# Attention kernel: the four search banks handed over in two pairs

**Profiler page.** How to read it: one execution, slowest core, us unless ns; L and a number is a source line. 1 busy time by engine, 2 the same in 40 slices (tenths; PEclk the granted TensorE clock), 3 DMA queues, 4 the chain that set the end, 5 groups by cost and what they waited for, 6 DMA issues and landing times.

```text
span 2818.2 us, 54512 instructions
## 1 busy us (share of the span) xinstructions
PE 2577.2 (91%) x19401; PEld 1143.0 (41%) x19424; DVE 1656.0 (59%) x1340; ACT 1552.7 (55%) x2830; POOL 1054.0 (37%) x654
## 2 busy tenths in 40 slices
PE   3899999999996999999999999999999999796785
PEld 1344444444442444444444444444344344342232
DVE  6633443544454676776776766766767667562433
ACT  3422222222224776776776777777677777674341
POOL 1000000000004555654654655556555556453442
PEclk9999999999997999999999999999999999997898
DMA  7211011011006122122122121221221221203443
GB/s 270 94 63 38 25 63 62 12 51 63 31 33 139 36 64 71 38 65 59 44 72 52 45 76 38 59 75 33 64 64 47 65 52 50 54 19 107 150 137 120
DMA packets 168624, 190.34 MB, mean 68 GB/s; under 512 B 94948, under 2 KB 113892, under 8 KB 168372
## 3 DMA queue, kind: packets, MB, share of 16 engines
q1 hardware_dynamic: 163988, 175.02, 21.4%
q10 hardware_dynamic: 4384, 11.82, 1.3%
HBM read 110.91 MB, written 75.76 MB: 66 GB/s over the span
## 4 chain that ended last, share of the span: by engine, by line
PE 54%; issue 6%; ACT 4%; DMA 2%; POOL 2%; DVE 2%; SPq 0%; ACTq 0%; POOLq 0%
PE scores_out L1086 18%; PE scores_out L1115 16%; PE scores_out L1127 9%; PE search L907 5%; ACT probs L1286 3%; PE search L925 2%; PE search L1181 1%; PE scores_out L1091 1%; PE search L930 1%; POOL probs_low L1040 1%; DMA parts<-inverse_scratch 1%; POOL parts L1065 1%; DVE row_max L940 1%; PE scores_out L1109 1%; PE search L914 1%
## 5 line engine op out<-in xcount | busy, mean ns | idle before, releaser
L1286 ACT ACTIVATE probs<-scores_out 128x512 f32<-128x512 f32 (+3 forms) x2304 | 1230.3, 560 | 548.4 <-PE scores_out L1086 332.0
L1040 POOL TENSOR_TENSOR probs_low<-probs 128x1024 f16<-128x1024 f32 (+1 forms) x576 | 957.1, 1663 | 764.8 <-ACT probs L1286 757.6
L940 DVE TENSOR_REDUCE row_max<-search 128x4 f32<-128x2048 f32 x420 | 963.0, 2293 | 340.2 <-PE search L907 340.2
L1086 PE MATMUL scores_out<-q_sb,k_sb 97*64 97x512 f16 (+3 forms) x4608 | 820.9, 373 | 94.7 <-ACT probs L1286 45.2
L1115 PE MATMUL scores_out<-probs,v_sb 128*64 128x512 f32 (+1 forms) x2304 | 614.7, 589 | 0.0
L1086 PEld LDWEIGHTS scores_out<-q_sb,k_sb 97*64 97x64 f16 x4608 | 271.8, 108 | 720.5 <-ACT probs L1286 543.2
L323 PE MATMUL gate_up_ps<-xt_part,gate_up 128*128 128x512 f16 x1536 | 341.4, 381 | 5.2 <-ACT gate L421 3.8
L1127 PE MATMUL scores_out<-probs,v_parts 128*64 128x512 bf16 (+2 forms) x2304 | 344.0, 358 | 0.0
L1021 POOL MEMSET k_sb<- 1x4096 f16 x1 | 3.5, 3506 | 757.2 <-POOLq L58 757.2
L1127 PE MATMUL scores_out<-probs_low,v_parts 128*64 128x512 f16 (+2 forms) x1152 | 230.4, 349 | 9.5 <-POOL probs_low L1040 9.5
L323 PEld LDWEIGHTS gate_up_ps<-xt_part,gate_up 128*128 128x128 bf16 x1536 | 147.7, 98 | 186.6 <-issue 8.7
(11 more groups left out here) (136 smaller groups left out, 1789.8 us busy)
## 6 DMA issues: line engine op xcount, KB each, us to landing
out_scratch<-out_sb SPq DMA_DIRECT2D x120, 256.0 KB
qk_scratch<-qk_part SPq DMA_DIRECT2D x128, 128.0 KB, 2.1
v_scratch<-v_rows SPq DMA_DIRECT2D x32, 512.0 KB, 2.6
v_sb<-v_scratch SPq DMA_DIRECT2D x16, 1024.0 KB, 11.6
parts<-out_scratch SPq DMA_DIRECT2D x32, 512.0 KB
attn_part<-qk_scratch SPq DMA_DIRECT2D x30, 512.0 KB
k_sb<-qk_scratch SPq DMA_DIRECT2D x96, 128.0 KB, 2.5
q_sb<-qk_scratch SPq DMA_DIRECT2D x48, 224.0 KB, 3.7
```

What stands on the lines that cost most here:

```text
L940: ins = nc.vector.reduce_max(row_max[:, g * TB:(g + 1) * TB, j], banks[:, :, :], AX.X)
L1040: nc.gpsimd.tensor_tensor(probs_low[:, buf, 0:width], probs[:, n % NP_BUF, 0:width], probs_high[:, n % NP_BUF, 0:width, 1], ALU.subtract)\
L1086: mm = nc.tensor.matmul(bank[h:h + 2 * D, 0:width], k_sb[s][0:ROWS + 1, j * P + h:j * P + h + 2 * D], q_sb[s][0:ROWS + 1, i * QT + q0:(i + ...
L1286: nc.scalar.activation(probs[:, n % NP_BUF, col:col + width], scores[m % BANKS][:, 0:width], ACT.Exp, scale=EXP_SCALE).then_inc(exp_done, 1)
```

**Starting point.**

| what | value |
|---|---|
| time, median of 3 | 2828.34 us |
| the profiled execution, its own time | 2820.01 us |
| its span | 2818.2 us |
| PE (TensorE matmul) busy | 2577.2 us, 91% |
| ACT (ScalarE) busy | 1552.7 us, 55% |
| DVE (VectorE) busy | 1656.0 us, 59% |
| maxima of "rows" batches, line 940 | 420, 963.0 us |
| matmuls of "rows" batches, line 907 | 1680, 166.7 us |
| mean granted TensorE clock | 0.972 of full speed |

**Reference program.**

```python
scores = jnp.einsum('bhqd,bhkd->bhqk', Qf, Kf) / jnp.sqrt(D)      # D = 32, T = 4096, 16 heads
scores = jnp.where(causal, scores, -jnp.inf)
probs = jax.nn.softmax(scores, axis=-1)
out = jnp.einsum('bhqk,bhkd->bhqd', probs, V)
...
x = x + attention(xn, ...) + ffn(xn, ...)
```

**Change tried.** Each search batch is now two batches of two banks: banks 0 and 1, and banks 2 and 3. Each has its own matmuls, its own wait of TensorE (for the batch two before, which used the same pair), its own maximum on VectorE and its own release. Both halves stand in the slot in which the whole batch stood. The matmuls of "rows" and "rest" are the same ones; those of "diag" are laid out anew, four block rows to a half (two per bank), with the same number of matmuls and of columns.

```diff
--- before.py
+++ after.py
@@ -707,9 +707,9 @@
 
 def search_batches():
     early, late = range(HALF_GROUPS), range(HALF_GROUPS, GROUPS)
-    rows = lambda groups: [("rows", g, j) for g in groups for j in range(g)]
-    return rows(early) + [("rest", 0, None)] + rows(late) + [("rest", 1, None)] \
-        + [("diag", g, None) for g in range(NB // (2 * TB))]
+    rows = lambda groups: [("rows", g, j, y) for g in groups for j in range(g) for y in (0, 1)]
+    rest = lambda half: [("rest", half, None, y) for y in (0, 1)]
+    return rows(early) + rest(0) + rows(late) + rest(1) + [("diag", g, None, None) for g in range(GROUPS)]
 
 
 PAIRS = score_pairs()
@@ -723,8 +723,8 @@
 
 EARLY_Q = T - QT
 EARLY_K = T // 2
-LATE_BATCH = BATCHES.index(("rows", HALF_GROUPS, 0))
-DIAG_BATCH = BATCHES.index(("diag", 0, None))
+LATE_BATCH = BATCHES.index(("rows", HALF_GROUPS, 0, 0))
+DIAG_BATCH = BATCHES.index(("diag", 0, None, None))
 BANKS = 2
 TILES = P // D
 REST = GROUPS - 1
@@ -754,7 +754,7 @@
 def batch_slots():
 
     order = [n for n in (*range(BEGIN_SLOT, NPAIR), *range(END_SLOT)) if in_halves(n - PV_LAG)]
-    return [order[c * len(order) // NBATCH] for c in range(NBATCH)]
+    return [order[c // 2 * 2 * len(order) // NBATCH] for c in range(NBATCH)]
 
 
 BATCH_SLOT = batch_slots()
@@ -888,9 +888,9 @@
 
 
         def pe_search(pe, base, c):
-            kind, g, j = BATCHES[c]
+            kind, g, j, y = BATCHES[c]
             b = base["buffer"]
-            banks = search_ps
+            banks = search_ps[:, c % 2 * 2:c % 2 * 2 + 2, :]
             if c == 0:
                 pe.wait_ge(rep_early[b], base["copies"])
                 pe.wait_ge(shift_ready, base["head"])
@@ -899,56 +899,53 @@
             if c == DIAG_BATCH:
                 pe.wait_ge(early_loaded[b], base["loads"])
                 pe.wait_ge(late_loaded[b], base["loads"])
-            if c > 0:
-                pe.wait_ge(search_used, base["chunk"] + c)
+            if c >= 2:
+                pe.wait_ge(search_used, base["chunk"] + (c - 1))
             if kind == "rows":
-                for x in range(TILES):
+                for x in (2 * y, 2 * y + 1):
                     tile = slice(x * D, (x + 1) * D)
-                    mm = nc.tensor.matmul(banks[:, x, :], q_rep[b][tile, g * P:(g + 1) * P],
+                    mm = nc.tensor.matmul(banks[:, x % 2, :], q_rep[b][tile, g * P:(g + 1) * P],
                                           k_rep[b][tile, j * QT:(j + 1) * QT], start=True, stop=True)
             elif kind == "rest":
-                for a in range(HALF_GROUPS):
-                    group = g * HALF_GROUPS + a
+                for a in (0, 1):
+                    group = g * HALF_GROUPS + 2 * y + a
                     for x in (2, 3):
-                        tile, bank, col = slice(x * D, (x + 1) * D), 2 * x - 4 + a // 2, a % 2 * 2 * P
-                        mm = nc.tensor.matmul(banks[:, bank, col:col + 2 * P],
+                        tile = slice(x * D, (x + 1) * D)
+                        mm = nc.tensor.matmul(banks[:, x - 2, a * 2 * P:(a + 1) * 2 * P],
                                               q_rep[b][tile, group * P:(group + 1) * P],
                                               k_rep[b][tile, group * QT:group * QT + 2 * P],
                                               start=True, stop=True)
             else:
-                first_row = g * 2 * TB
-                for bank, rows, blocks in ((0, (0, 2, 4, 6), 1), (1, (1, 3), 2), (2, (5, 7), 2)):
-                    width = blocks * P
-                    for x, at in enumerate(rows):
-                        r = first_row + at
-                        for h in HALVES:
-                            nc.tensor.matmul(banks[h:h + 2 * D, bank, x * width:(x + 1) * width],
-                                             q_sb[b][0:ROWS, r * P + h:r * P + h + 2 * D],
-                                             k_sb[b][0:ROWS, (r + 1) * P - width:(r + 1) * P],
-                                             start=True, stop=False)
-                        for h in HALVES:
-                            mm = nc.tensor.matmul(banks[h:h + 2 * D, bank, (x + 1) * width - P:(x + 1) * width],
-                                                  keep["ident16"][:, h:h + 2 * D], keep["mask_qk"][:, :],
-                                                  start=False, stop=True)
+                for x in range(TB):
+                    r, bank, blocks = g * TB + x, x // 2, 1 + x % 2
+                    col, width = x % 2 * P, blocks * P
+                    for h in HALVES:
+                        nc.tensor.matmul(banks[h:h + 2 * D, bank, col:col + width],
+                                         q_sb[b][0:ROWS, r * P + h:r * P + h + 2 * D],
+                                         k_sb[b][0:ROWS, (r + 1) * P - width:(r + 1) * P],
+                                         start=True, stop=False)
+                    for h in HALVES:
+                        mm = nc.tensor.matmul(banks[h:h + 2 * D, bank, col + width - P:col + width],
+                                              keep["ident16"][:, h:h + 2 * D], keep["mask_qk"][:, :],
+                                              start=False, stop=True)
             mm.then_inc(search_ready, 1)
 
         def dve_search(dve, base, c):
-            kind, g, j = BATCHES[c]
-            banks = search_ps
+            kind, g, j, y = BATCHES[c]
+            banks = search_ps[:, c % 2 * 2:c % 2 * 2 + 2, :]
             dve.wait_ge(search_ready, base["chunk"] + (c + 1))
             if kind == "rows":
-                ins = nc.vector.reduce_max(row_max[:, g * TB:(g + 1) * TB, j], banks[:, :, :], AX.X)
+                lo = g * TB + 2 * y
+                ins = nc.vector.reduce_max(row_max[:, lo:lo + 2, j], banks, AX.X)
             elif kind == "rest":
-                lo = g * HALF_GROUPS * TB
-                for y in (0, 1):
-                    ins = nc.vector.reduce_max(row_max[:, lo + 2 + y:lo + HALF_GROUPS * TB:TB, REST],
-                                               banks[:, 2 * y:2 * y + 2, :].rearrange("p k (r q) -> p (k r) q", q=2 * P), AX.X)
+                lo = (g * HALF_GROUPS + 2 * y) * TB
+                ins = nc.vector.reduce_max(row_max[:, lo:lo + 2 * TB, REST]
+                                           .rearrange("p (a x) -> p x a", a=2)[:, 2:4, :],
+                                           banks.rearrange("p x (a q) -> p x a q", a=2), AX.X)
             else:
-                lo = g * 2 * TB
-                nc.vector.reduce_max(row_max[:, lo:lo + 2 * TB:2, DIAG],
-                                     banks[:, 0, :].rearrange("p (r q) -> p r q", q=P), AX.X)
-                ins = nc.vector.reduce_max(row_max[:, lo + 1:lo + 2 * TB:2, DIAG],
-                                           banks[:, 1:3, :].rearrange("p k (r q) -> p (k r) q", q=2 * P), AX.X)
+                lo = g * TB
+                nc.vector.reduce_max(row_max[:, lo:lo + TB:2, DIAG], banks[:, :, 0:P], AX.X)
+                ins = nc.vector.reduce_max(row_max[:, lo + 1:lo + TB:2, DIAG], banks[:, :, P:3 * P], AX.X)
             ins.then_inc(search_used, 1)
 
         def dve_max(dve, base):
```

**Outcome.** The kernel needs nearly the same time, 0.26% less.

The changed kernel takes 2822.49 us (median of 8 runs, 2818.41 to 2826.91), the kernel before 2830.89 us (8 runs, 2825.14 to 2832.57). The ratio is 0.9974 with a 95% interval of 0.9963 to 0.9985: a gain of 8.4 us, 4.2 to 10.5 us by the interval. The profiled executions lie the other way round, 2820.01 us before (5 us under the lowest of the eight runs) and 2826.91 us after (the slowest of the eight). So the traces are compared by stretches, not by their spans.

What follows compares the result with a forecast made beforehand. The prediction took TensorE's whole-buffer handshake with VectorE to bind the 2.84 us pattern, ScalarE's exponentials close behind. A gain of 0.05 us over 420 batches, 21 us, less 6 us, left 15 us: 2813 us, range 2788 to 2838 us.

Steps and rivals of the forecast that it cites:

- the handshake holds the pattern of 2.84 us: Attention stage: TensorE's search load waits for VectorE's maximum over the whole buffer, starting 0.10 us after it; this binds.
- the exponentials bind hardly later: Attention stage: the score load follows ScalarE's second exponential by 0.10 us; ScalarE's 0.40 us of idle time limits the gain.
- The term of the sum that failed: Search batches: 0.05 us gained per batch out of an average 0.18 us load wait; 420 batches give 21 us.
- The deduction: Search on TensorE: 6 us off the gain for the second wait and the pairs' matmuls no longer overlapping fully.
- the way to a slower time: Second pair regularly waits, search takes 0.40 not 0.33 us: 29 us over 420 batches, near 2857 us; slower by over 0.2%: 0.22.
- VectorE's extra work: VectorE's maxima: two take 2.44 us against 2.29; its former 0.55 us idle per period covers the extra 0.15 us.

**Why the direction was right and the size was not.**

**What happened.** Releasing four PSUM banks in two pairs made the kernel 8.4 us faster (2830.89 to 2822.49 us; ratio 0.9974, 0.9963 to 0.9985), where 15 us were forecast. It is the release that gives the time: with the whole release put back in the changed kernel the ratios to the kernel before were 0.999 (one wait) and 1.0001 (two waits). The main cause of the small gain is that TensorE seldom waits for VectorE. Most of the attention stage is a pattern of 2.84 us that TensorE's own matmuls fill, and the change left it at 2.84 us. TensorE's matmuls stand still ahead of a search for 12.7 us in all, which became 8.6 us, and in five of a head's 33 repeats VectorE held TensorE for 0.04 us, which the change took away and mostly gave back.

**That the handshake holds the pattern of 2.84 us: wrong.** This was read from a weight load that started 0.10 us behind VectorE's maximum and showed 0.23 us of idle time put down to VectorE. The pattern stayed at 2.84 us with the release in pairs. With a maximum over half the columns, where VectorE is done more than a microsecond early, it stayed at 2.85 us, and the same 0.23 us ahead of the load was then put down to "issue". The score matmuls ahead of the load stream in that time. The semaphore was only the last event that the profile could name. The handshake does hold the shorter repeats at the causal diagonal: they take 2.80 us with a maximum of 2.29 us, 2.84 us with two maxima of 2.36 us and a whole release, and 2.76 us with short maxima or the release in pairs.

**That the exponentials bind hardly later: wrong for most repeats.** With exponentials of 448 instead of 512 columns the repeats of 2.84 us on which the forecast was built stayed, with and without the release in pairs, though the kernels took 2811.05 and 2811.56 us. ScalarE limits the repeats that also hold an output copy (2.96 us, which fell to 2.85 us) and five others of a head, which fell by 0.04 to 0.05 us.

**What does hold it: TensorE's own stream.** With search matmuls of 256 instead of 512 columns, and nothing else changed against the kernel with short maxima, the pattern fell from 2.84 to 2.73 us and the time by 29.4 us. The Trainium skill, on the page "Perfetto Trace Analysis", section "Identifying the Most-Contended Engine", warns that matmul busy time is no good measure of how near TensorE is to its limit. The traces agree: TensorE is busy for 91% of the span in the kernel before and 91% in this run, which is 40 us faster. The run with shorter matmuls told it.

**The term of the sum that failed.** The gain was put at 0.05 us for each of 420 batches, 21 us, as a part of the 0.18 us that the search's loads seemed to wait on average. Those loads show 62.8 us of such waiting after the change where they showed 63.4 us before it. The second head of a loop turn, with 28 such batches, went from 104.06 to 104.00 us: 0.002 us a batch. Places with more to gain were in the same tables, in the matmul rows. Four searches in a row ahead of the loop waited 2.40 us three times and got 1.47 us shorter in all; in the last turn, where VectorE has other work, one wait of 3.17 us became two of 2.08 and 0.74 us.

**The deduction and the way to a slower time.** 6 us were taken off for the second wait and for pairs that overlap less. In most repeats no such cost is seen: TensorE comes to the second pair when it is free, and from search to next score it is 0.32 to 0.33 us in both kernels. But at the diagonal TensorE comes earlier, the second pair waits for VectorE, and the search takes 0.40 us, just as the way to a slower time had it. That was so in 51 searches from 1000 to 2400 us, 0.08 us each, 4 us in all, not in all 420. So the deduction was of the right size, and the gain that it was taken from was not. VectorE's extra work (two maxima in 2.36 us instead of one in 2.29 us) was absorbed in the pattern of 2.84 us, as forecast.

**How much of the 8.4 us is accounted for.** In the two traces the stretch from the first score to the start of the last turn takes 1552.4 us before and 1547.2 us after, 5.2 us less: 1.4 us in the head with the searches ahead of the loop, 0.3 us in the seven second heads, 3.5 us in the six heads that hold a turn of the loop. In the last turn the waits fall from 5.5 to 4.7 us. The 3.5 us are doubtful. The idle time at those six turns fell from 25.4 to 20.8 us, but it is 20.5 us with the whole release as well, and 21.5 us in the kernel before with shorter exponentials, whose TensorE and VectorE programs are unchanged. So it varies without this change, and some 2 to 3 us are placed, where the interval begins at 4.2 us. Against its own kernel with the whole release the changed one is 4.5 to 7.6 us ahead by the ratios, of which waits of 13.2 and 13.6 us instead of 8.6 us, and second heads of 104.18 us instead of 104.00 us, can give the main part. But with shorter exponentials in both kernels the release in pairs gave nothing (2811.05 and 2811.56 us). The rest is open. From the last turn to the last score the changed kernel's trace is even 8.6 us longer (353.1 and 361.7 us); other kernels lie between, and with one trace of each the runs cannot say what is chance there. The new layout of the diag batches was not tried alone.

**What to carry to other kernels.**

Idle time ahead of a weight load is not by itself a wait of TensorE while the matmul row beside it shows none: the matmul in front may be streaming. An empty bracket on the matmul row is no proof either, since a wait of 0.04 us hid behind a matmul's modelled end. What tells is a second kernel in which the suspected engine is early: steps from start to start that stay the same were TensorE's own, and only less matmul time shortens them. And a period read from one repeat should be read from several, as the repeats of one loop can have different limits. What a finer release is worth is then mostly in matmul rows that have idle time of their own, found where searches or tiles stand back to back.

**What the runs showed of the hardware.**

- Matmuls on 97 or 128 rows and then on four tiles of 32 rows do not follow each other as closely as two of one kind. A step of two 512-column score matmuls takes 0.22 us ahead of others (1811.69 to 1812.13 us for two steps), but 0.31 us ahead of a search, and a search takes 0.32 us. The loads of a search start together with its matmuls (1810.26 and 1810.27 us), where those of a product with V start 0.22 us ahead of theirs (1811.91 and 1812.13 us). With VectorE done long before, both stay so. No run here shows the reason.
- Two semaphore increments and two waits for four row-tiled matmuls instead of one of each left the distance from search to score at 0.32 to 0.33 us where both pairs were free. Where the second pair was released later, its matmuls came 0.08 us behind the first pair's, and the search took 0.40 us.
- At the turn of the loop TensorE idles 3.1 to 5.1 us with nothing waited for. The idle time of six turns was between 20.5 and 25.4 us in eight kernels. It was 20.5 us in two kernels whose loop bodies differ by 66 instructions of TensorE, and 25.4 us in another whose body is as long as the shorter one's, so the length does not order it.
